# A fused mask and row maximum for each head of self-attention, and the order of one DMA queue at the start of cross attention

## The chip, the cores and the metric

The kernel runs on one core of a Trainium2 chip. Its engines are TensorE (PE; its weight loads are listed as PEld), VectorE (DVE), ScalarE (ACT), GpSimd (POOL) and SyncE (SP, which here only issues DMAs). Each engine works through its own queue in order and waits for semaphores that the others raise. The metric is the device time of one execution in microseconds; less is better.

## The reference

One decoder layer in fp32 on 8 batches of 112 tokens of width 512: self-attention with 16 heads of width 32 and a band mask, cross attention with 16 heads of width 128 to a context of 375 rows of width 256, and a mixture of 8 experts with two chosen for each token; each block is followed by a residual sum and a layer norm.

```python
q, k, v = x @ wq.T, x @ wk.T, x @ wv.T                     # 16 heads of 32
scores = einsum('bihd,bjhd->bhij', q, k) * scale
scores = where(idx[None, :] - idx[:, None] > 32, -inf, scores)
x = layernorm(x + (softmax(scores) @ v) @ wo.T)

q, k, v = x @ Wq, ctx @ Wk, ctx @ Wv                       # 16 heads of 128, ctx 375 x 256
x = layernorm(x + (softmax(rmsnorm(q) @ rmsnorm(k).T * scale) @ v) @ Wo)

x = layernorm(x + shared_ffn(x) + sum of the two chosen experts, weighed)
```

## The kernel before

Matrix products are kept at fp32 precision by splitting each operand into a high part (rounded) and a low part (the rest) and adding three products; names that end in `_hi` and `_lo` are these parts. ScalarE or GpSimd mostly makes the high part, VectorE or GpSimd the low one. All order is written by hand: each engine has a Python loop that emits its queue, and named semaphores tie the queues together.

**Self-attention** (`self_attention`) works in 32 units: 8 batches times 4 quads of four heads. A pipeline of 41 slots runs over them. In slot s, TensorE makes the scores of unit s (four products of 112 x 112 into four banks of `scores_ps`), then the output of unit s-3 (`o_ps`), then the transposed probabilities of unit s-2 (`probsT_ps`), and after these the projections, values and output products that the slot has been given. VectorE adds the mask to the scores of unit s into `masked` (L515), takes the row maximum (L519, `row_max`), later in the slot sums the exponentials of unit s-1 (L541) and inverts the sums (L544). GpSimd multiplies the probabilities of unit s-2 by these inverses (L374), then subtracts the row maximum of unit s (L393). ScalarE takes the exponential of unit s-1 (L446). TensorE may overwrite `scores_ps` once the mask of the unit before has been added (semaphore `masked_done`). `masked` and `row_max` have two buffers.

**Cross attention** (`cross_and_experts`) runs 64 units: 8 pairs of heads times 8 batches, one a slot, with a lag of several slots between the steps; a pair of heads is thus a period of eight slots, and its weights (`wq`, `wk`, `wv`, `wo`) are loaded once a period. The values are never formed: the probabilities are multiplied with the context itself in natural layout (`nat`, `context_of`, L1655 to L1660, into `c_ps`; semaphore `c_ready`) two slots behind the scores. In the first period each batch's context tile is loaded raw, split into its two parts in `nat` and stored to DRAM (`ctx_split`, `store_nat`); from the second period on the split tile is loaded back (`load_nat`), 750 KB for each batch, into one of two buffers. `load_nat` for unit u waits until unit u-2 has been multiplied. SyncE's queue issues all of this in program order. Between the stores of the first period and the first two reloads stand the load of the expert gate's weights and `clear(0)`, which sends zeros from `y_sb` to a third of the DRAM tensor `sorted_x`. GpSimd sets `y_sb` to zero in slot 10 (L1026, semaphore `consts_set`). GpSimd also adds an epsilon to the keys' mean squares once a slot (`xa_k_ms`, L1007) and in slots 4, 12, 20 and so on splits the query weights of the next pair (`wq_hi`, L81; `wq_lo`). The experts follow behind the last slot.

```python
# SyncE, behind the stores of the first period
sp.dma_start(gate_w, gateT); sp.dma_start(gate_b, ...)
sp.wait_ge(xs["consts_set"], 1)
clear(0)
sp.wait_ge(sem["nat_0_stored"], 16 * HALF)
sp.wait_ge(sem["nat_1_stored"], 16 * HALF)
load_nat(0, 0, B)
load_nat(1, 0, B + 1)
```

## Time and profile before

| | |
|---|---|
| three timed runs | 1151.48, 1157.84 and 1758.19 us, median 1157.84 |
| the profiled execution's own time | 1145.54 us |
| its span, first to last instruction | 1143.8 us |
| mean granted TensorE clock | 0.965 of full speed |
| PE busy | 1059.4 us (93%) |
| PEld busy | 938.6 us (82%) |
| DVE busy | 702.9 us (61%) |
| ACT busy | 528.1 us (46%) |
| POOL busy | 510.6 us (45%) |

The busy times are sums over the whole span; the engines work beside each other, so they don't add up to it. The remaining 1.7 us of the profiled execution lie outside the span. Self-attention's slots lie between about 25 us and 163 us, cross attention between 173 us and 870 us, the experts behind it.

### The profile page before, as it was taken

How to read it: one execution, taken by the hardware profiler on the slowest of the kernel's cores; microseconds unless marked ns; L12 is line 12 of the kernel's file. 1: busy time of each engine (PE TensorE's matmuls, PEld its weight loads, DVE VectorE, ACT ScalarE, POOL GpSimd, SP SyncE). 2: the span in 40 equal slices, each digit the busy share in tenths (PEclk: the TensorE clock that was granted, in tenths of full speed). 3: DMA queues.
4: the chain of work that ended last, by engine and by line, in shares of the span. 5: the costliest groups of instructions: out<-in, count | busy, mean ns of one | idle time of the engine just before them, and what ended most of it. 6: DMA issues, size and time to landing. Idle time of an engine off the chain costs nothing.

```text
span 1143.8 us, 20147 instructions
## 1 busy us (share of the span) xinstructions
PE 1059.4 (93%) x7134; PEld 938.6 (82%) x7134; DVE 702.9 (61%) x1218; ACT 528.1 (46%) x1034; POOL 510.6 (45%) x466
## 2 busy tenths in 40 slices
PE   6988867999499999999999999999988979999997
PEld 5855536899499999999999999999987857777786
DVE  4367873666267666666666666766786445445447
ACT  5344532564145444544554545454543325555520
POOL 0256662754153353353444534533464334444443
PEclk9988988999789999999999999999999989999999
DMA  8001003331322323323322322333320448999943
GB/s 294 36 29 55 2 1 82 127 139 61 129 90 109 102 89 110 105 101 110 105 97 101 117 105 76 116 122 99 139 74 16 183 180 330 380 392 378 348 124 113
DMA packets 44697, 153.45 MB, mean 134 GB/s; under 512 B 3705, under 2 KB 3705, under 8 KB 41569
## 3 DMA queue, kind: packets, MB, share of 16 engines
q1 hardware_dynamic: 42400, 145.38, 35.6%
q0 software_dynamic: 2240, 7.34, 1.9%
q8 instruction: 34, 0.56, 0.2%
q14 instruction: 23, 0.18, 0.0%
HBM read 130.04 MB, written 22.66 MB: 134 GB/s over the span
## 4 chain that ended last, share of the span: by engine, by line
PE 64%; issue 6%; POOL 6%; DVE 4%; ACT 2%; DMA 1%; another core or an unknown queue 1%; POOLq 0%; DVEq 0%; SPq 0%; ACTq 0%
PE ex_raw_ey_ps L1871 5%; PE xa_y_ps L86 4%; PE xa_y_ps L88 4%; PE xa_y_ps L87 4%; PE ex_raw_gu_ps L86 4%; PE ex_raw_gu_ps L88 4%; PE ex_raw_gu_ps L87 4%; PE xa_k_ps L86 3%; PE xa_k_ps L88 3%; PE xa_k_ps L87 3%; PE xa_c_ps L1660 3%; PE xa_c_ps L1655 3%; PE xa_c_ps L1656 3%; PE xa_turn_ps L1691 3%; PE xa_y_ps L1640 2%
## 5 line engine op out<-in xcount | busy, mean ns | idle before, releaser
L1007 POOL TENSOR_TENSOR xa_k_ms<-xa_k_ss,xa_sum_eps 125x6 f32<-125x6 f32 x64 | 12.9, 201 | 276.5 <-DVE xa_k_ss L1308 276.5
L1293 DVE TENSOR_TENSOR xa_kT_lo<-xa_turn_ps,xa_kT_hi 128x750 fp32r<-128x750 f32 x63 | 59.2, 940 | 122.7 <-ACT xa_kT_hi L1113 122.7
L1022 POOL TENSOR_TENSOR xa_probs<-xa_probs,xa_inv_sum 112x750 f32<-112x750 f32 x63 | 97.9, 1554 | 63.5 <-DVE xa_inv_sum L1342 63.5
L86 PE MATMUL xa_k_ps<-land_xa_wk_hi,land_xa_ctx 128*125 128x256 f32 x384 | 113.9, 297 | 2.8 <-PEq L205 1.7
L1655 PE MATMUL xa_c_ps<-xa_probsT_hi,xa_nat 125*128 125x224 f32 x384 | 93.7, 277 | 18.8 <-DMA xa_nat<-ctx_split 16.1
L88 PE MATMUL xa_k_ps<-land_xa_wk_lo,land_xa_ctx 128*125 128x256 f32 x384 | 111.1, 289 | 0.0
L87 PE MATMUL xa_k_ps<-land_xa_wk_hi,land_xa_ctx 128*125 128x256 f32 x384 | 111.1, 289 | 0.0
L1656 PE MATMUL xa_c_ps<-xa_probsT_hi,xa_nat 125*128 125x224 f32 x384 | 93.5, 277 | 0.0
L1655 PEld LDWEIGHTS xa_c_ps<-xa_probsT_hi,xa_nat 125*128 125x128 f32 x384 | 74.5, 194 | 20.0 <-DMA xa_nat<-ctx_split 16.3
L1010 POOL TENSOR_TENSOR xa_k_inv<-xa_k_ms,neg_half 125x6 f32<-125x6 f32 x64 | 84.9, 1326 | 8.4 <-POOL xa_k_ms L1007 6.7
L1135 ACT ACTIVATE xa_probs<-xa_scores_ps,xa_bias,xa_q_scale 112x375 f32<-112x375 f32 x126 | 82.7, 662 | 8.5 <-DVE xa_bias L1318 5.6
L1109 ACT ACTIVATE xa_k_sq<-xa_k_ps 125x512 f32<-125x512 f32 x64 | 38.3, 598 | 104.6 <-PE xa_k_ps L88 104.6
L1129 ACT CAST xa_probsT_hi<-xa_turn_ps 125x672 fp32r<-125x672 f32 x62 | 44.7, 721 | 80.0 <-PE xa_turn_ps L1733 80.0
L86 PEld LDWEIGHTS xa_k_ps<-land_xa_wk_hi,land_xa_ctx 128*125 128x125 f32 x384 | 74.8, 195 | 6.0 <-issue 3.1
L87 PEld LDWEIGHTS xa_k_ps<-land_xa_wk_hi,land_xa_ctx 128*125 128x125 f32 x384 | 74.9, 195 | 2.6
L1656 PEld LDWEIGHTS xa_c_ps<-xa_probsT_hi,xa_nat 125*128 125x128 f32 x384 | 74.6, 194 | 0.4
L88 PEld LDWEIGHTS xa_k_ps<-land_xa_wk_lo,land_xa_ctx 128*125 128x125 f32 x384 | 74.8, 195 | 0.0
L1288 DVE TENSOR_TENSOR xa_cT_lo<-xa_c_ps,xa_cT_hi 128x448 fp32r<-128x448 f32 x61 | 37.9, 621 | 53.1 <-ACT xa_cT_hi L1104 53.1
L1308 DVE TENSOR_REDUCE xa_k_ss<-xa_k_sq 125x6 f32<-125x768 f32 x64 | 60.8, 951 | 13.7 <-ACT xa_k_sq L1117 13.7
L1660 PE MATMUL xa_c_ps<-xa_probsT_lo,xa_nat 125*128 125x224 f32 x384 | 65.4, 280 | 1.3 <-DVE xa_probsT_lo L1324 1.3
L393 POOL TENSOR_TENSOR sa_masked<-sa_masked,sa_row_max 112x448 f32<-112x448 f32 x32 | 30.9, 966 | 78.8 <-DVE sa_row_max L519 78.8
L1104 ACT CAST xa_cT_hi<-xa_c_ps 128x448 fp32r<-128x448 f32 x61 | 32.5, 533 | 68.7 <-PE xa_c_ps L1660 68.7
(324 smaller groups left out, 3300.9 us busy)
## 6 DMA issues: line engine op xcount, KB each, us to landing
xa_nat<-ctx_split SPq DMA_DIRECT2D x56, 750.0 KB
ex_raw_raw<-in_w_units SPq DMA_DIRECT2D x15, 1408.0 KB, 7.9
ex_raw_raw<-in_w_units SPq DMA_DIRECT2D x15, 768.0 KB
land_ex_raw<-in_w_units SPq DMA_DIRECT2D x8, 1408.0 KB, 8.9
land_ex_raw<-in_w_units SPq DMA_DIRECT2D x8, 768.0 KB, 8.1
ctx_split<-xa_nat SPq DMA_DIRECT2D x8, 750.0 KB
sorted_x<-ex_raw_y_sb SPq DMA_DIRECT2D x7, 768.0 KB, 10.6
ex_raw_x_nat<-sorted_x SPq DMA_DIRECT2D x21, 256.0 KB, 8.7
```

What stands on the lines that cost most here:

```text
L86: pe.matmul(out, st_hi, mv_hi, start=first, stop=False)
L87: pe.matmul(out, st_lo, mv_hi, start=False, stop=False)
L88: return pe.matmul(out, st_hi, mv_lo, start=False, stop=last)
L1010: pool.tensor_tensor(k_inv[0:KT, :], k_ms[0:KT, :], env["neg_half"][0:KT, 0:2 * KT_N], ALU.pow).then_inc(sem["kinv_done"], 1)
L1022: pool.tensor_tensor(probs[0:T, u % 2], probs[0:T, u % 2], inv_sum[0:T, u % 2, :].unsqueeze(2).broadcast_to([T, 2, KV]), ALU.mult).then_in ...
L1135: act.activation(probs[0:T, u % 2, h, :], scores_ps[0:T, h, 0:KV], ACT.Exp, bias=bias[0:T, u % 2, h:h + 1], scale=q_scale[0:T, u % B // HA ...
L1293: dve.tensor_tensor(kT_lo[:, :, 0:KV], turn_ps[:, :, 0:KV], kT_hi[:, :, 0:KV].bitcast(F32), ALU.subtract).then_inc(sem["kT_lo_done"], 1)
L1308: dve.tensor_reduce(k_ss[0:KT, :], k_sq[0:KT, :].rearrange("p (a d) -> p a d", d=XA_DH), AX_X, ALU.add).then_inc(sem["kss_done"], 1)
L1655: pe.matmul(c_view[:, c], nat[0:KT, u % 2, 0, at], probsT_hi[0:KT, :, cols], start=(t == 0), stop=False)
L1656: pe.matmul(c_view[:, c], nat[0:KT, u % 2, 1, at], probsT_hi[0:KT, :, cols], start=False, stop=False)
L1660: mm = pe.matmul(c_view[:, c], nat[0:KT, u % 2, 0, at], probsT_lo[0:KT, :, cols], start=False, stop=(t == KT_N - 1))
L1871: mm = pe.matmul(ey_ps[:, n % 2, :], hT[:, c * P:(c + 1) * P], raw[u % RING][:, w], start=(c == 0), stop=(c == HC - 1))
```

## The change

**First part.** For each of the four heads of a unit VectorE executes one fused instruction (`tensor_tensor_reduce`): it adds mask and scores of 112 columns, writes the sum to `masked`, and gives the row's maximum to one column of `row_max`. It takes the place of the addition and the reduction over four heads. The semaphore `masked_done` goes; TensorE's next scores and GpSimd's subtraction wait for the fourth `max_ready` of the unit.

**Second part.** In SyncE's queue the first reload of a split context tile stands in front of the gate's loads, the second behind these, and `clear(0)` behind both. Each reload waits for the stores of its own buffer alone.

```diff
-                    wait(pool, "max_ready", u + 1)
+                    wait(pool, "max_ready", QUAD * (u + 1))
...
                     wait(dve, "scores_ready", u + 1)
                     wait(dve, "exp_done", u - 1)
-                    dve.tensor_tensor(masked[0:T, u % 2], scores_ps[0:T, :, 0:T], mask[0:T],
-                                      ALU.add).then_inc(sem["masked_done"], 1)
-                    wait(dve, "masked_done", u + 1)
                     wait(dve, "shifted_done", u - 1)
-                    dve.tensor_reduce(row_max[0:T, u % 2, :], masked[0:T, u % 2], AX_X, ALU.max).then_inc(sem["max_ready"], 1)
+                    for r in range(QUAD):
+                        dve.tensor_tensor_reduce(out=masked[0:T, u % 2, r, :], in0=scores_ps[0:T, r, 0:T], in1=mask[0:T, r, :], scale=1.0,
+                                                 scalar=LOWEST, op0=ALU.add, op1=ALU.max,
+                                                 accum_out=row_max[0:T, u % 2, r:r + 1]).then_inc(sem["max_ready"], 1)
...
-                    wait(pe, "masked_done", u)
+                    wait(pe, "max_ready", QUAD * u)
...
+            sp.wait_ge(sem["nat_0_stored"], 16 * HALF)
+            load_nat(0, 0, B)
             sp.dma_start(gate_w, gateT).then_inc(xs["gate_loaded"], 16)
             sp.dma_start(gate_b, gate_bias.partition_broadcast(P)).then_inc(xs["gate_loaded"], 16)
+            sp.wait_ge(sem["nat_1_stored"], 16 * HALF)
+            load_nat(1, 0, B + 1)
             sp.wait_ge(xs["consts_set"], 1)
             clear(0)
-            sp.wait_ge(sem["nat_0_stored"], 16 * HALF)
-            sp.wait_ge(sem["nat_1_stored"], 16 * HALF)
-            load_nat(0, 0, B)
-            load_nat(1, 0, B + 1)
```

VectorE's queue from the end of the third slot of self-attention into the fourth, before:

```order
L541 TENSOR_REDUCE sa_row_sum<-sa_probs 112x4 [waits sa_exp_done]
L544 RECIPROCAL sa_inv_sum<-sa_row_sum 112x4 [waits sa_sum_ready]
L515 TENSOR_TENSOR sa_masked<-sa_scores_ps,sa_mask 112x448 [waits sa_exp_done,sa_scores_ready]
L519 TENSOR_REDUCE sa_row_max<-sa_masked 112x4 [waits sa_shifted_done,sa_masked_done]
L536 TENSOR_TENSOR sa_oT_lo<-sa_o_ps,sa_oT_hi 128x112 [waits sa_oT_hi_done]
```

The same place after the change; ISA is the fused instruction, and each is followed by a second row that writes one column of `row_max`:

```order
L542 TENSOR_REDUCE sa_row_sum<-sa_probs 112x4 [waits sa_exp_done]
L545 RECIPROCAL sa_inv_sum<-sa_row_sum 112x4 [waits sa_sum_ready]
L518 ISA sa_masked,sa_row_max<-sa_scores_ps,sa_mask 112x112 [waits sa_shifted_done,sa_exp_done,sa_scores_ready]
L518 ISA sa_row_max 112x1
L518 ISA sa_masked,sa_row_max<-sa_scores_ps,sa_mask 112x112
```

Two rows have become four pairs, of which the first and the start of the second are shown; the row of `sa_oT_lo` follows behind the fourth as it did behind the two. The wait for `shifted_done` stands at the first.

SyncE's queue from behind the last store of the first period to the first weights of the loop, before (`xa_nat<-ctx_split` is a reload, `sorted_x<-ex_raw_y_sb` the zeros):

```order
L872 DMA ex_raw_gate_w<-in_gateT 128x32
L873 DMA ex_raw_gate_b<-in_gate_bias 128x8
L854 DMA sorted_x<-ex_raw_y_sb 128x3x512 [waits ex_consts_set]
L845 DMA xa_nat<-ctx_split 125x2x768 [waits xa_c_ready,xa_nat_1_stored,xa_nat_0_stored]
L845 DMA xa_nat<-ctx_split 125x2x768 [waits xa_c_ready]
L880 UNCONDITIONAL_BRANCH
L880 ISA
L851 ISA [waits xa_first_wq_lo_done]
L851 DMA land_xa_wq_raw<-in_w_pairs 128x1024
L851 ISA [waits xa_first_wk_lo_done]
L851 DMA land_xa_wk_raw<-in_w_pairs 128x512
```

The same stretch after the change:

```order
L846 DMA xa_nat<-ctx_split 125x2x768 [waits xa_c_ready,xa_nat_0_stored]
L875 DMA ex_raw_gate_w<-in_gateT 128x32
L876 DMA ex_raw_gate_b<-in_gate_bias 128x8
L846 DMA xa_nat<-ctx_split 125x2x768 [waits xa_c_ready,xa_nat_1_stored]
L855 DMA sorted_x<-ex_raw_y_sb 128x3x512 [waits ex_consts_set]
L881 UNCONDITIONAL_BRANCH
L881 ISA
L852 ISA [waits xa_first_wq_lo_done]
L852 DMA land_xa_wq_raw<-in_w_pairs 128x1024
L852 ISA [waits xa_first_wk_lo_done]
L852 DMA land_xa_wk_raw<-in_w_pairs 128x512
```

The first reload has moved ahead of three transfers and the wait for `ex_consts_set`, the second ahead of the zeros and that wait; the query and key weights stand directly behind the zeros.

## Rows read from the trace of the kernel before

**Rows 1.** Waits of TensorE, 300 to 860 us: total us, times, longest us.

```profile
PE xa_c_ps L1655 <- DMA xa_nat<-ctx_split: 16.1, 1, 16.1
```

**Rows 2.** Chain of waits, 288 to 304 us: start us, us, what.

```profile
289.64 0.47 POOL ex_raw_y_sb L1026
...
290.13 0.40 SPq L854
...
290.65 12.25 DMA xa_nat<-ctx_split
```

**Rows 3.** SyncE's queue in order of time: start us, us, DMA issue.

```profile
257.49 10.68 SPq L840 DMA_DIRECT2D ctx_split<-xa_nat  x2
...
268.79 0.57 SPq L873 DMA_DIRECT2D ex_raw_gate_b<-in_gate_bias  x1
```

**Rows 4.** TensorE in order of time: start us, us, instruction, idle before and releaser.

```profile
267.02 0.50 PE L1660 MATMUL xa_c_ps<-xa_probsT_lo,xa_nat 125*128 125x224 f32 x3
...
279.14 0.50 PE L1660 MATMUL xa_c_ps<-xa_probsT_lo,xa_nat 125*128 125x224 f32 x3
...
302.95 0.55 PE L1655 MATMUL xa_c_ps<-xa_probsT_hi,xa_nat 125*128 125x224 f32 x1 [16.13 <-DMA xa_nat<-ctx_split]
```

**Rows 5.** Waits, 60 to 175 us (self-attention): total us, times, longest us.

```profile
DVE sa_masked L515 <- PE sa_scores_ps L621: 14.3, 16, 1.8
...
PE sa_probsT_ps L639 <- POOL sa_probs L374: 12.4, 12, 1.9
...
PE sa_scores_ps L621 <- DVE sa_masked L515: 0.5, 1, 0.5
```

**Rows 6.** GpSimd in order of time, three periods of eight slots.

```profile
285.29 0.20 POOL L1007 TENSOR_TENSOR xa_k_ms<-xa_k_ss,xa_sum_eps 125x6 f32<-125x6 f32 x1 [5.93 <-DVE xa_k_ss L1308]
...
339.14 0.20 POOL L1007 TENSOR_TENSOR xa_k_ms<-xa_k_ss,xa_sum_eps 125x6 f32<-125x6 f32 x1 [6.12 <-DVE xa_k_ss L1308]
...
389.55 0.20 POOL L1007 TENSOR_TENSOR xa_k_ms<-xa_k_ss,xa_sum_eps 125x6 f32<-125x6 f32 x1 [5.93 <-DVE xa_k_ss L1308]
...
403.44 1.89 POOL L81 TENSOR_TENSOR land_xa_wq_hi<-land_xa_wq_raw,zero 128x1024 fp32r<-128x1024 f32 x1
...
422.07 0.20 POOL L1007 TENSOR_TENSOR xa_k_ms<-xa_k_ss,xa_sum_eps 125x6 f32<-125x6 f32 x1 [5.16 <-DVE xa_k_ss L1308]
...
472.48 0.20 POOL L1007 TENSOR_TENSOR xa_k_ms<-xa_k_ss,xa_sum_eps 125x6 f32<-125x6 f32 x1 [5.93 <-DVE xa_k_ss L1308]
...
503.43 0.21 POOL L1007 TENSOR_TENSOR xa_k_ms<-xa_k_ss,xa_sum_eps 125x6 f32<-125x6 f32 x1 [3.58 <-DVE xa_k_ss L1308]
```

**Rows 7.** DMA issues, 289 to 304 us: count, KB, us to landing.

```profile
land_xa_wq_raw<-in_w_pairs SPq DMA_DIRECT2D x1, 512.0 KB, 17.1
```

**Rows 8.** DMA issues, 375 to 425 us.

```profile
land_xa_wq_raw<-in_w_pairs SPq DMA_DIRECT2D x1, 512.0 KB, 10.6
```

**Rows 9.** VectorE in order of time, one self-attention slot.

```profile
106.07 0.62 DVE L515 TENSOR_TENSOR sa_masked<-sa_scores_ps,sa_mask 112x448 f32<-112x448 f32 x1 [0.93 <-PE sa_scores_ps L621]
106.73 0.62 DVE L519 TENSOR_REDUCE sa_row_max<-sa_masked 112x4 f32<-112x448 f32 x1
107.27 0.26 DVE L536 TENSOR_TENSOR sa_oT_lo<-sa_o_ps,sa_oT_hi 128x112 fp32r<-128x112 f32 x1
107.45 0.61 DVE L541 TENSOR_REDUCE sa_row_sum<-sa_probs 112x4 f32<-112x448 f32 x1
108.09 0.18 DVE L544 RECIPROCAL sa_inv_sum<-sa_row_sum 112x4 f32<-112x4 f32 x1
```

**Rows 10.** One line of VectorE: duration ns min, median, max; first, last start us.

```profile
L1411 DVE MATCH_VALUE_LOAD ex_raw_top_i<-ex_raw_top_v,ex_raw_chosen x7: 72/73/92, 891.2 to 892.1; 128x8 f32 x7
```

**Rows 11.** Page, costliest groups: busy us, mean ns, idle before.

```profile
L1135 ACT ACTIVATE xa_probs<-xa_scores_ps,xa_bias,xa_q_scale 112x375 f32<-112x375 f32 x126 | 82.7, 662 | 8.5 <-DVE xa_bias L1318 5.6
L1109 ACT ACTIVATE xa_k_sq<-xa_k_ps 125x512 f32<-125x512 f32 x64 | 38.3, 598 | 104.6 <-PE xa_k_ps L88 104.6
```

**Rows 12.** SyncE's queue in order of time, start of cross attention.

```profile
173.48 0.69 SPq L836 DMA_DIRECT2D xa_nat_raw<-in_ctx_nat  x2
```

More of the change, by code:

```diff
@@ L200, in self_attention @@
     N = QUADS * B
+    LOWEST = -3.0e38
     SLOTS = N + 9
@@ L231, in self_attention @@
         names = """x_loaded ctx_loaded wo_loaded xT_hi_done xT_lo_done wv_hi_done wv_lo_done consts_set ctx_hi_done ctx_lo_done
-            wo_hi_done wo_lo_done v_ready v_copied proj_ready proj_copied scores_ready masked_done max_ready shifted_done
+            wo_hi_done wo_lo_done v_ready v_copied proj_ready proj_copied scores_ready max_ready shifted_done
             sum_ready exp_done inv_ready probs_done probsT_ready probsT_copied o_ready oT_hi_done oT_lo_done y_ready
```

## The prediction

> **What bounds the kernel now.** I read the per-engine waits first, then the chain of work that ended last around the longest wait, then the queues that meet there, and last the self-attention stage on VectorE. From 300 us to 860 us one wait stands out on TensorE: the first product with the reloaded context tile stands 16.1 us for a DMA, and no other product does [rows 1]. The chain shows why. GpSimd clears a scratch tile at 289.64, behind its normalisation of the probabilities; SyncE, which had been waiting for that clear, then sends the zeros at 290.13 and only after them the two tile loads at 290.65; the load takes 12.25 us [rows 2]. SyncE's queue had been free of its other work since 268.79 + 0.57 = 269.4 [rows 3]. The load itself needs only that seven context products are done, and the seventh ends at 267.02 + 0.50 = 267.5 [rows 4]. So the load starts some 23 us later than it could, and TensorE pays 16.13 of these, from 302.95 - 16.13 = 286.82 on [rows 4].
>
> In self-attention no single engine is full. TensorE waits 12 times for normalised probabilities, 12.4 us in all, and VectorE waits 16 times for scores, 14.3 us in all [rows 5]: the two take turns, and VectorE's share of the turn is what the other half of the change touches.
>
> **The loads in front.** After the change SyncE issues the first load right behind the last store, whose issue ends at 257.49 + 10.68 = 268.2 [rows 3]: say 268.3. With the same 12.25 us that it takes now beside three other transfers [rows 2], it lands at 280.6, 6.2 us before TensorE wants it at 286.8. Its cover is thus the context products of slots 9 and 10. The two gate loads move behind it; their first reader is GpSimd in the next slot, more than 20 us on, so they cost nothing. The second load waits for the eighth product, which ends at 279.14 + 0.50 = 279.6 [rows 4], and then has until the product after the stalled one: with 12.25 us it lands at 291.9, and the stalled product will then only just have ended. The zeros still wait for GpSimd's clear, at 290.1, which does not depend on the stall. What they now block is the query weights and all behind them.
>
> What the stall is worth is more than its 16.13 us, since the pipeline around it also has to start up again. The same work comes back every eight slots, so I price it by GpSimd's rows of one statistic (k_ms) from slot 10 to slot 13 of the period: 339.14 - 285.29 = 53.85 us with the stall; 422.07 - 389.55 = 32.52 one period later; 503.43 - 472.48 = 30.95 two periods later [rows 6]. Both later periods run the same instructions without the stall. So the gain is 53.85 - 32.52 = 21.3 us at least and 53.85 - 30.95 = 22.9 us at most. I take **-21.3**, the period next to it. It reaches the end of the kernel, because TensorE has no other long wait for a DMA up to 860 us [rows 1], and the expert weights' loads are started by the attention's own progress, so they move along.
>
> What is late next is the query weights of the following head pair. GpSimd splits them 403.44 - 389.55 = 13.89 us after slot 10's statistic one period later [rows 6], so after the change it wants them at 285.29 + 13.89 = 299.2. SyncE issues them right behind the zeros, at about 290.6. Their landing took 17.1 us here with two tile loads directly ahead, and 10.6 us one period later [rows 7, 8]. 10.6 gives 301.2, 2.0 us late, and GpSimd's lateness in that slot goes to TensorE undamped. With both tile loads already landed less is ahead of them than in either case, so the cost lies between 0 and 2.0 us; I take **+1.0**.
>
> **The mask and the maximum.** Removed in each of 32 slots: one 448-wide addition out of PSUM (0.62 us) and one 448-wide maximum (0.62 us). From the start of the first to the start of the next instruction the pair takes 107.27 - 106.07 = 1.20 us [rows 9]. Added: four instructions of 112 columns a slot, each of which the compiled program shows as two on VectorE: the sweep, and one that writes the maximum into a single column. The trace of before has neither, so I bound them. Below: the nearest sweep is the 112-wide subtraction out of PSUM, 107.45 - 107.27 = 0.18 us to the next start [rows 9]; the nearest instruction that moves next to no data is the value load of the index search, 0.073 us [rows 10]. Together 4 x 0.253 = 1.01 us, so 0.19 us less than now. Above: the full durations with no overlap, 0.26 for the subtraction and 0.18 for the reciprocal of four columns [rows 9]: 4 x 0.44 = 1.76 us, 0.56 more than now. The only accumulated output in this trace is ScalarE's: 375 columns with a row sum take 662 ns, while 512 columns without one take 598 [rows 11], so such an output is not free there.
>
> On the path: each of TensorE's 12 waits for probabilities stands behind one reciprocal on VectorE, which stands behind that slot's pair, and in some cases behind the pair of the slot before. So 0.19 less a slot gives at most 12 x 0.19 = 2.3 us back (the slot before is then set by the scores, not by VectorE), and 0.56 more costs up to 2 x 12 x 0.56 = 13.4 us. As the subtraction shows that a next instruction starts before the last has ended (107.45 is before 107.53), I trust the lower end more, and as the new instruction is in no row I give nothing for it: **0**, with -2.3 and +13.4 kept for the range.
>
> The Trainium skill (VectorE: DVE Perf Modes, sections "The DRAIN you can't avoid" and "Rules for kernel authors") speaks against this half: the next instruction does not start until the pipe is empty, fusing brings nothing by itself, and the count of instructions is what to keep small; here two become eight. By that rule the slot would cost the upper end. The trace disagrees on the start: the row sum begins 0.08 us before the subtraction in front of it has ended [rows 9].
>
> Two waits change hands. GpSimd's subtraction and TensorE's next scores now wait for the fourth maximum. TensorE's waited until now for the addition alone, half a microsecond sooner; queued behind it are the output product and the transposes. But TensorE stood for that addition only once, 0.5 us in all [rows 5], and the transposes behind it wait for GpSimd anyway, so I cost this at nothing; without that cover it would be about 0.6 us a slot.
>
> **Rivals.** (1) *VectorE pays for the split*: the upper end holds, +13.4 us at most, some +8 typically (half of the waits stand behind two slots); with -21.3 and +1.0 the time is about 12 us under now. For it: eight instructions for two, and an operation of its own kind. Against it: the overlap of two instructions there [rows 9]. (2) *The query weights become the wait*: they land after 17.1 us as here, at 307.7, 8.5 us late, and the net is about -13 us. For it: the zeros stand directly ahead; against it: the 17.1 had two tile loads ahead. (3) *The loads don't get out early enough*: the first tile's store, or the queue behind it, holds the load until the stall is back in part; 1145 at worst, net 0. For it: the last store goes out only just before it; against it: 6.2 us of slack. (4) *Slower than before*: one new instruction for 112 columns costs as much as one of 448 does now and more, because its start, not its width, is the price. Then VectorE sets the pace in all 32 slots; its 14.3 us of waiting are used up first. The break-even with -21.3 is at (21.3 + 14.3) / 32 = 1.11 us more a slot, 0.58 us a head. At 0.75 us a head the slot grows by 1.80 us: 32 x 1.80 - 14.3 - 21.3 = +22 us, some 1168. For it: nothing in the trace shows this operation; against it: the 112-wide subtraction takes 0.26 [rows 9].
>
> **How the numbers follow.** -21.3 + 1.0 + 0 = -20.3 us. Against the profiled execution's own 1145.5 us this is 1125.2. Two of the three timed runs, 1151.48 and 1157.84, stand 6 and 12 above the profiled one; I carry the smaller distance over and give **1131** for a timed run. Chances: forecast 0.65, rival 1 0.16, rival 2 0.08, rival 3 0.06, rival 4 0.05. The range: below, -22.9 - 2.3 = -25.2 with no distance carried over is 1120, less 4 us for the scatter between runs: 1116. Above, rivals 1 and 2 (net -12) on a run of 1157.84 give 1146; I stop at 1147, which leaves out rival 4 and most of 3. Two per cent, about what a measurement of this kernel can tell from no change, is 23 us: the lower part of the forecast passes it (22.9 + 2.3), so about half of 0.65 lies near the line and I give 0.34 to faster, 0.63 to within, 0.03 to slower.
>
> **What the profile of the changed kernel would show.** The 16.1 us wait gone, or under 1 us, and the stretch from slot 10 to slot 13 at 31 to 33 us. The first tile load issued near 268 and the zeros still near 290. The split of the query weights about 14 us after slot 10's statistic; later by more than 1 us is rival 2. On VectorE the start of the first sweep to the start of the subtraction at 1.0 to 1.2 us; near 1.8 is rival 1. The first load of cross attention, now at 173.48 [rows 12], within 3 us of that. It would be wrong if a sweep is much dearer than any row here, or if the wait reappears under another transfer's name.

## The result, and the profile after

| | before | after |
|---|---|---|
| median of 10 timed executions, us | 1151.31 | 1123.94 |
| all but one of each, us | 1145.01 to 1157.84 | 1120.98 to 1127.6 |
| ratio | | 0.9769, 95% interval 0.9739 to 0.9799 |
| the profiled execution's own time, us | 1145.54 | 1121.16 |
| its span, us | 1143.8 | 1119.4 |

The changed kernel is faster by 2.3%, some 26 us; one execution of each (1758.19 and 2499.93) stands far apart from its others and is left out of the second line and of the ratio. On the chip of the last experiments the same kernel gave 0.9757 [0.9725, 0.979].

Where the profiled 24.4 us come from follows from the starts of two kinds of rows in both traces: the first sweep of each self-attention slot on VectorE (32 slots) and GpSimd's statistic k_ms of each cross-attention slot (numbered from 0, as in [rows 6]).

| stretch | before | after | difference |
|---|---|---|---|
| start to the first sweep | 25.46 | 26.71 | +1.25 |
| first to last slot's sweep | 153.17 - 25.46 = 127.71 | 146.62 - 26.71 = 119.91 | -7.80 |
| last sweep to k_ms of slot 0 | 179.24 - 153.17 = 26.07 | 173.72 - 146.62 = 27.10 | +1.03 |
| slot 0 to slot 10 | 285.29 - 179.24 = 106.05 | 281.68 - 173.72 = 107.96 | +1.91 |
| slot 10 to slot 13 | 53.85 [rows 6] | 314.79 - 281.68 = 33.11 | -20.74 |
| slot 13 to the end of the span | 804.66 | 804.61 | -0.05 |

The loads' stretch did what the forecast said. A second gain, in self-attention, is larger than its bound of 2.3 us, and some 3 us of it are given back before slot 10. SyncE's queue of after in order of time, which answers to [rows 3] and to the issues of [rows 2], with the first load in front of the gate loads, the second behind them, and the zeros (sorted_x) and the query weights after:

```profile
263.81 0.75 SPq L841 DMA_DIRECT2D ctx_split<-xa_nat  x1
264.67 0.76 SPq L846 DMA_DIRECT2D xa_nat<-ctx_split  x1
...
276.10 0.76 SPq L846 DMA_DIRECT2D xa_nat<-ctx_split  x1
286.51 0.41 SPq L855 DMA_DIRECT2D sorted_x<-ex_raw_y_sb  x1
287.30 0.37 SPq L852 DMA_DIRECT2D land_xa_wq_raw<-in_w_pairs  x1
```

TensorE's longest waits of after, 300 to 860 us (total us, times, longest us), where [rows 1] had 16.1 for a DMA. No DMA is left among them:

```profile
PE xa_y_ps L1641 <- DVE xa_oT_lo L1347: 2.9, 6, 0.9
PE xa_c_ps L1656 <- ACT xa_probsT_hi L1130: 1.8, 2, 0.9
```

GpSimd of after in order of time, slots 10 to 13, against [rows 6]. The split of the query weights comes 296.15 - 281.68 = 14.47 us behind slot 10's statistic and shows no idle time in front of it (no bracket), so the weights were there:

```profile
281.68 0.20 POOL L1008 TENSOR_TENSOR xa_k_ms<-xa_k_ss,xa_sum_eps 125x6 f32<-125x6 f32 x1 [5.93 <-DVE xa_k_ss L1309]
...
296.15 1.90 POOL L81 TENSOR_TENSOR land_xa_wq_hi<-land_xa_wq_raw,zero 128x1024 fp32r<-128x1024 f32 x1
...
314.79 0.20 POOL L1008 TENSOR_TENSOR xa_k_ms<-xa_k_ss,xa_sum_eps 125x6 f32<-125x6 f32 x1 [5.17 <-DVE xa_k_ss L1309]
```

Their landing, from the DMA issues of after between 255 and 300 us (count, KB, us to landing), took 5.3 us instead of 17.1 [rows 7]:

```profile
land_xa_wq_raw<-in_w_pairs SPq DMA_DIRECT2D x1, 512.0 KB, 5.3
```

```profile
105.06 0.28 DVE L518 CUSTOM_DVE_ANT_0 sa_masked<-sa_scores_ps,sa_mask 112x112 f32<-112x112 f32 x1 [1.49 <-PE sa_scores_ps L622]
105.26 0.08 DVE L518 DVE_READ_ACCUMULATOR2_ANT sa_row_max<- 112x1 f32 x1
105.26 0.27 DVE L518 CUSTOM_DVE_ANT_0 sa_masked<-sa_scores_ps,sa_mask 112x112 f32<-112x112 f32 x1
105.45 0.08 DVE L518 DVE_READ_ACCUMULATOR2_ANT sa_row_max<- 112x1 f32 x1
...
105.84 0.08 DVE L518 DVE_READ_ACCUMULATOR2_ANT sa_row_max<- 112x1 f32 x1
105.84 0.27 DVE L537 TENSOR_TENSOR sa_oT_lo<-sa_o_ps,sa_oT_hi 128x112 fp32r<-128x112 f32 x1
```

Read the starts, not the durations: a read starts together with the next sweep, so it takes no turn of its own, and a head costs 105.26 - 105.06 = 0.20 us. From the first sweep to the subtraction it is 105.84 - 105.06 = 0.78 us, against 1.20 in [rows 9]: 0.42 us less a slot. The waits of after between 60 and 175 us, against [rows 5]:

```profile
DVE sa_masked L518 <- PE sa_scores_ps L622: 17.0, 15, 2.2
...
PE sa_probsT_ps L640 <- POOL sa_probs L375: 11.4, 13, 1.8
...
PE sa_scores_ps L622 <- DVE sa_row_max L518: 1.7, 2, 1.5
```

TensorE's waits for probabilities, from which the prediction worked out what a shorter pair can give, went from 12.4 to 11.4 us only. That row alone doesn't account for 7.8 us. The first load of cross attention came 173.48 - 168.16 = 5.32 us earlier than in [rows 12]:

```profile
168.16 0.68 SPq L837 DMA_DIRECT2D xa_nat_raw<-in_ctx_nat  x2
```

### The profile page after: what moved, and what is told of

Read it like the earlier page. It is cut to its first block, busy times and chain, and to the rows that moved or that the text cites. A ratio compares the mean times of both kernels' runs of the same rounds, so it can differ in the third digit from the quotient of the medians.

```text
span 1119.4 us, 20310 instructions
## 1 busy us (share of the span) xinstructions
PE 1052.1 (94%) x7134; PEld 933.2 (83%) x7134; DVE 692.1 (62%) x1410; ACT 528.3 (47%) x1034; POOL 510.8 (46%) x466
## 4 chain that ended last, share of the span: by engine, by line
PE 66%; POOL 6%; issue 5%; DVE 4%; ACT 2%; another core or an unknown queue 1%; POOLq 0%; DVEq 0%; ACTq 0%
PE ex_raw_ey_ps L1872 5%; PE xa_y_ps L86 5%; PE xa_y_ps L88 5%; PE xa_y_ps L87 5%; PE ex_raw_gu_ps L86 4%; PE ex_raw_gu_ps L88 4%; PE ex_raw_gu_ps L87 4%; PE xa_k_ps L86 4%; PE xa_k_ps L88 3%; PE xa_k_ps L87 3%; PE xa_c_ps L1661 3%; PE xa_turn_ps L1692 3%; PE xa_c_ps L1657 3%; PE xa_c_ps L1656 3%; PE xa_y_ps L1641 3%
## 5 line engine op out<-in xcount | busy, mean ns | idle before, releaser
L1309 DVE TENSOR_REDUCE xa_k_ss<-xa_k_sq 125x6 f32<-125x768 f32 x64 | 60.8, 950 | 13.4 <-ACT xa_k_sq L1118 13.4
L1315 DVE TENSOR_REDUCE xa_row_max<-xa_scores_ps 112x2 f32<-112x750 f32 x63 | 58.5, 929 | 0.0
```

What stands on the lines that cost most here:

```text
L1309: dve.tensor_reduce(k_ss[0:KT, :], k_sq[0:KT, :].rearrange("p (a d) -> p a d", d=XA_DH), AX_X, ALU.add).then_inc(sem["kss_done"], 1)
L1315: dve.tensor_reduce(row_max[0:T, u % 2, :], scores_ps[0:T, :, 0:KV], AX_X, ALU.max).then_inc(sem["max_done"], 1)
```

## The experiments

The theory: the two parts are separate gains, the stall worth some 20 us and VectorE's shorter pair some 5 us, which counts in those slots in which VectorE's work is what the slot lasts. The rivals: the parts share one gain; the earlier maximum counts, not VectorE's time; and, after the first four runs, that half of the second gain is TensorE's clock. The results together; the kernel before was run again on each chip, and the ratio is against those runs. The brackets hold the 95% interval. The loads alone and the changed kernel were run and traced a second time.

| kernel | median (range), us | ratio to before [95%] |
|---|---|---|
| loads alone | 1130.76 (1125.52 to 1137.55) | 0.983 [0.9796, 0.9863] |
| one instruction a head alone | 1141.69 (1139.08 to 1151.92) | 0.9945 [0.9916, 0.9975] |
| changed, VectorE held behind the maximum | 1127.39 (1125.49 to 1131.14) | 0.9815 [0.9787, 0.9842] |
| changed, VectorE held ahead of it | 1126.2 (1123.79 to 1131.38) | 0.9807 [0.9777, 0.9837] |
| changed, second load behind | 1125.19 (1124.31 to 1128.64) | 0.98 [0.9773, 0.9827] |
| loads alone, fillers in all slots | 1128.65 (1126.17 to 1132.49) | 0.9826 [0.98, 0.9853] |
| common maximum | 1122.34 (1117.32 to 1124.28) | 0.9779 [0.9751, 0.9806] |
| common maximum as ScalarE's bias | 1126.21 (1118.28 to 1129.41) | 0.9806 [0.977, 0.9841] |
| loads alone, fillers in two of four slots | 1131.48 (1127.43 to 1135.01) | 0.9798 [0.9767, 0.983] |
| loads alone, again | 1134.05 (1129.3 to 1138.82) | 0.9838 [0.9807, 0.987] |
| common maximum, fillers in two of four | 1125.68 (1120.94 to 1129.65) | 0.9745 [0.971, 0.9781] |
| changed, again | 1125.57 (1123.24 to 1128.51) | 0.9757 [0.9725, 0.979] |

### Each part alone

The loads alone: the kernel before, with this and nothing of self-attention.

```diff
+            sp.wait_ge(sem["nat_0_stored"], 16 * HALF)
+            load_nat(0, 0, B)
             sp.dma_start(gate_w, gateT).then_inc(xs["gate_loaded"], 16)
             sp.dma_start(gate_b, gate_bias.partition_broadcast(P)).then_inc(xs["gate_loaded"], 16)
+            sp.wait_ge(sem["nat_1_stored"], 16 * HALF)
+            load_nat(1, 0, B + 1)
```

> The kernel before with the second part of the change alone: the two tile loads stand in front, the mask and the maximum are as before. Theory (the gain is the loads' stall, priced by the stretch of GpSimd's statistic from slot 10 to slot 13, plus a smaller share of self-attention): -20 to -21 us against the kernel before, the stretch near 33 us, the first load of cross attention near 173.5 as before. Rival (the two parts share one gain): close to the whole -26 us. Rival (the loads bring less and self-attention more): -15 us or less.

Measured: ratio 0.983, and 0.017 x 1150.57 = 19.6 us less; the second time 0.9838 (18.7 us). Slot 10 to slot 13 takes 325.32 - 292.19 = 33.13 us. The rival of one shared gain falls. One expected number was missed: the profiled execution's first load of cross attention came at 180.29, not near 173.5. Its self-attention took 132.29 us from the first sweep to the last, where the same code took 127.71 in the kernel before. TensorE's clock, below, bears on this.

The other part alone: the four instructions a head and their counts, and the loads where they were.

```diff
-                    dve.tensor_tensor(masked[0:T, u % 2], scores_ps[0:T, :, 0:T], mask[0:T],
-                                      ALU.add).then_inc(sem["masked_done"], 1)
...
-                    dve.tensor_reduce(row_max[0:T, u % 2, :], masked[0:T, u % 2], AX_X, ALU.max).then_inc(sem["max_ready"], 1)
+                    for r in range(QUAD):
+                        dve.tensor_tensor_reduce(out=masked[0:T, u % 2, r, :], in0=scores_ps[0:T, r, 0:T], in1=mask[0:T, r, :], scale=1.0,
+                                                 scalar=LOWEST, op0=ALU.add, op1=ALU.max,
+                                                 accum_out=row_max[0:T, u % 2, r:r + 1]).then_inc(sem["max_ready"], 1)
```

> The kernel before with the first part alone: one instruction a head for mask and maximum, the loads stay behind the zeros. Theory (self-attention gets shorter by 0.42 us on VectorE in each of about 12 slots that wait for it, and this reaches the end): -4 to -6 us, the first load of cross attention near 168, the wait for the reloaded tile still 16 us. Rival (what self-attention gives is lost again where cross attention begins, as 1.9 us of it were lost between its first and second slot): -3 us or less, with the first load of cross attention near 168 all the same. Rival (0, as the prediction had it): the first load of cross attention near 173 and no gain.

Measured: 0.0055 x 1150.57 = 6.3 us less, just beyond the theory's 4 to 6, with an interval from 2.9 to 9.7. The interval alone would hardly part this from the rival's 3 us or less; the trace does: slot 10's statistic comes at 278.96, which is 285.29 - 278.96 = 6.33 us sooner than before, so nothing is lost on the way. The first load of cross attention came at 167.12. The stall stands as before, only earlier. TensorE in order of time, the product with the reloaded tile, against [rows 4]:

```profile
296.73 0.55 PE L1656 MATMUL xa_c_ps<-xa_probsT_hi,xa_nat 125*128 125x224 f32 x1 [16.24 <-DMA xa_nat<-ctx_split]
```

So the stall moves with the pipeline and doesn't swallow what self-attention gives. 19.6 + 6.3 = 25.9 us, and the two together measured 26.6: within their intervals the parts add up.

### VectorE's time or the maximum's

A maximum of 448 columns over the constant mask, into a spare tile that nobody reads, was added in each slot, once behind the four instructions and once ahead of them.

```diff
+                    dve.tensor_reduce(spare[0:T, u, :], mask[0:T], AX_X, ALU.max)
```

> The changed kernel with one more maximum of 448 columns on VectorE in each of the 32 slots, over the constant mask into a spare tile that nobody reads, right behind the four new instructions: VectorE is held about 0.55 us longer a slot, the maximum itself is not later. Theory (what counts is VectorE's time ahead of the reciprocal, in about 12 of the slots): +6 to +7 us against the changed kernel, which is 12 times 0.55. Rival (what counts is when the maximum reaches GpSimd): 0 to +1 us. Rival (every slot counts): +17 us.

> The changed kernel with the same further maximum of 448 columns over the constant mask, but ahead of the four new instructions (behind the wait for the scores): VectorE is held about 0.55 us longer a slot and the maximum is later by as much. Theory (VectorE's time ahead of the reciprocal): +6 to +7 us, the same as with the instruction behind. Rival (the earlier maximum is what counts): +6 us or more here and nothing with it behind. Rival (every slot counts): +17 us.

Measured against the changed kernel, by the ratios to before: (0.9815 - 0.9769) x 1150.57 = +5.3 us behind, (0.9807 - 0.9769) x 1150.57 = +4.4 us ahead, on different chips and each with an interval of some 4 us to both sides. Within these intervals it costs as much behind the maximum as ahead of it, so it is VectorE's time that counts; the rival of the earlier maximum falls, and so does the one of every slot (+17). In the traces the sweeps' stretch grew from 119.91 to 128.31 and 128.03 us, more than the time did; part of this is put down to TensorE's clock, below. In the steady part, from slot 18 on, one interval of each four grows by the whole 0.53, from 3.11 to 3.64 us, and the others by 0 to 0.2. Which one, VectorE of the changed kernel shows in order of time:

```profile
110.78 0.28 DVE L518 CUSTOM_DVE_ANT_0 sa_masked<-sa_scores_ps,sa_mask 112x112 f32<-112x112 f32 x1 [0.48 <-PE sa_scores_ps L622]
...
111.57 0.68 DVE L526 TENSOR_TENSOR resid<-resid,sa_y_ps 128x512 f32<-128x512 f32 x1
112.17 0.68 DVE L138 TENSOR_TENSOR xT_lo<-sa_proj_ps,xT_hi 128x512 fp32r<-128x512 f32 x1
112.77 0.38 DVE L537 TENSOR_TENSOR sa_oT_lo<-sa_o_ps,sa_oT_hi 128x224 fp32r<-128x224 f32 x1
113.06 0.61 DVE L542 TENSOR_REDUCE sa_row_sum<-sa_probs 112x4 f32<-112x448 f32 x1
113.71 0.18 DVE L545 RECIPROCAL sa_inv_sum<-sa_row_sum 112x4 f32<-112x4 f32 x1
113.89 0.28 DVE L518 CUSTOM_DVE_ANT_0 sa_masked<-sa_scores_ps,sa_mask 112x112 f32<-112x112 f32 x1
```

In this slot VectorE also adds the residual and splits a projected tile, and the next slot's sweep at 113.89 stands directly behind the reciprocal with no bracket: VectorE is full. In the other slots of these four the sweep waits for scores, and a longer or shorter pair changes mostly that wait. That row with no bracket is what the prediction should have looked for. The trace of before has it as well, on 11 of the 31 sweeps behind the first one; VectorE of before in order of time, the slot of the same kind:

```profile
119.11 0.18 DVE L544 RECIPROCAL sa_inv_sum<-sa_row_sum 112x4 f32<-112x4 f32 x1
119.30 0.63 DVE L515 TENSOR_TENSOR sa_masked<-sa_scores_ps,sa_mask 112x448 f32<-112x448 f32 x1
```

### The second load

```diff
-            sp.wait_ge(sem["nat_1_stored"], 16 * HALF)
-            load_nat(1, 0, B + 1)
             sp.wait_ge(xs["consts_set"], 1)
             clear(0)
+            sp.wait_ge(sem["nat_1_stored"], 16 * HALF)
+            load_nat(1, 0, B + 1)
```

> The changed kernel with only the first tile load in front; the second stands behind the zeros again. Theory (the stall came from the first load alone): the second is issued near 287.5, the product that reads it is due near 293, so it has 6 us; a tile load took 12.25 us beside three other transfers, and alone it may take about half: 0 to +6 us against the changed kernel, and the stretch of the statistic from slot 10 to slot 13 at 33 to 39 us. Rival (both had to move): the stall comes back one slot later with most of its 16 us, +12 us or more. Rival (the second's place is free): 0, stretch 33.

Measured: 0.98, (0.98 - 0.9769) x 1146.98 = +3.6 us against the changed kernel on another chip, which the intervals don't separate. The trace does: slot 10 to slot 13 takes 321.54 - 281.89 = 39.65 us, 6.5 more than in the changed kernel. TensorE of this kernel in order of time:

```profile
300.00 0.55 PE L1656 MATMUL xa_c_ps<-xa_probsT_hi,xa_nat 125*128 125x224 f32 x1 [6.28 <-DMA xa_nat<-ctx_split]
```

The load behind the zeros is issued at 287.24 and TensorE goes on at 300.00. So both loads had to move, but not with the rival's 12 us: the first alone would have left 6.5 of the 20.7 us, about a third, which is the theory's upper edge.

### TensorE's clock

Before and after differ in one more column of self-attention: the granted clock. Three stretches of one row each, 85 to 115 us (busy us and counts of PE, PEld, DVE, ACT, POOL, then the clock, DMA share, GB/s), of the kernel before, of after, and of the loads alone the second time:

```profile
85.00:115.00 30.00, 26.23 (x208) 17.60 (x208) 23.52 (x53) 14.19 (x31) 18.53 (x21) 0.83 0.15 53
```

```profile
85.00:115.00 30.00, 25.05 (x240) 16.64 (x240) 24.60 (x123) 16.55 (x36) 21.36 (x24) 1.00 0.15 53
```

```profile
85.00:115.00 30.00, 25.81 (x210) 17.09 (x210) 23.17 (x52) 13.39 (x30) 18.85 (x20) 0.83 0.14 53
```

1.00 is the upper level (2.4 GHz), 0.50 the lower (1.2 GHz), and a value between is a mean over both. What it does is seen in TensorE's rows of the kernel before, in order of time: behind a wait of 1.28 us for probabilities the next scores take 0.73 instead of 0.46 us, and the next transposes 1.00 instead of 0.60.

```profile
100.61 0.46 PE L621 MATMUL sa_scores_ps<-sa_kT,sa_qT 32*112 32x112 f32 x8
...
102.68 0.60 PE L639 MATMUL sa_probsT_ps<-ident,sa_probs 112*112 112x112 f32 x4 [1.28 <-POOL sa_probs L374]
...
105.27 0.73 PE L621 MATMUL sa_scores_ps<-sa_kT,sa_qT 32*112 32x112 f32 x8
...
106.46 1.00 PE L639 MATMUL sa_probsT_ps<-ident,sa_probs 112*112 112x112 f32 x4
```

After, in the same part of self-attention, has waits of 0.87 and 0.68 us there, and all its scores take 0.46:

```profile
98.81 0.60 PE L640 MATMUL sa_probsT_ps<-ident,sa_probs 112*112 112x112 f32 x4 [0.87 <-POOL sa_probs L375]
100.45 0.46 PE L622 MATMUL sa_scores_ps<-sa_kT,sa_qT 32*112 32x112 f32 x8
101.92 0.60 PE L640 MATMUL sa_probsT_ps<-ident,sa_probs 112*112 112x112 f32 x4 [0.68 <-POOL sa_probs L375]
104.53 0.46 PE L622 MATMUL sa_scores_ps<-sa_kT,sa_qT 32*112 32x112 f32 x8
```

To tell cause from company, TensorE was given work in its waits, with VectorE's old pair: four transposes of the constant mask ahead of the real ones, which overwrite them. First in all slots:

```diff
-                    wait(pe, "probs_done", u + 1)
                     wait(pe, "probsT_copied", u)
+                    for r in range(QUAD):
+                        pe.transpose(probsT_ps[0:T, r * T:(r + 1) * T], mask[0:T, r, :], ident[0:T, 0:T])
+                    wait(pe, "probs_done", u + 1)
```

> The kernel with the loads in front and mask and maximum as before, plus four further transposes of the constant mask on TensorE in each slot, just ahead of its wait for the probabilities; nobody reads what they write, the real ones overwrite it. They take about 0.36 us at full clock and lie in waits that average 1.0 us where there is one. Theory (half of what self-attention gained is TensorE's clock, which in the slots between 85 and 115 us stands at 0.62 to 0.83 in the kernel before and at 1.00 in the changed one, behind stalls of TensorE): the clock stands near 1.00 there, the two long intervals between slots get 1 us shorter each, and the time is 2 to 3 us below that of the loads alone (-22 us or more against the kernel before). Rival (the clock is no part of it, only VectorE's shorter interval is): 0 to +6 us against the loads alone, since the fillers cost 0.36 us in the slots without a wait.

Measured: 0.9826, 20.0 us below before, like the loads alone (19.6): as time, nothing, and the stretch takes 128.02 us. The clock stands at 1.00 from 95 us on, but in the slots without a wait the interval grows from 3.33 to 3.71 and from 2.39 to 2.77. The two long intervals of the expectation, 6.24 and 5.64 us, are 4.07 and 4.09 here; but the loads alone, run again (below), had 4.40 and 4.10 at the same places with no filler, so little of that drop can be put down to the fillers. So the fillers were put into two of four slots only (with `s % 4 < 2`), those with the waits, and run beside the two kernels to compare with.

> The loads in front, mask and maximum as before, and four further transposes of the constant mask on TensorE, this time only in the two of four slots in which TensorE stands for the probabilities (slots 0 and 1 of each four). With them in every slot the clock stood at 1.00 from 95 us on, but the slots without a wait grew by 0.38 us each. Theory (the clock is the other half of self-attention's gain): the clock is held as with all fillers, the slots without a wait keep 3.33 and 2.40 us, first to last sweep takes about 124 us against 128 with all fillers, 132 with the loads alone and 120 in the changed kernel, and the time is 3 to 6 us below the loads alone. Rival (the fillers of the other two slots were what held the clock): first to last sweep at 128 us or more, the time as with the loads alone.

> The loads alone a second time, as the partner of the kernel with the fillers on the same chip: -20 us against the kernel before. Theory of the clock: its granted clock between 85 and 115 us lies below 0.9 again. Rival (the low clock there was chance in the first execution): it stands near 1.00, and first to last sweep takes 124 us or less without any filler.

> The changed kernel itself on the chip of these three: -26 us against the kernel before, about 4 to 6 us below the loads alone; first to last sweep near 120 us and the clock between 85 and 115 us near 1.00. Rival (the first execution's clock was chance): first to last sweep at 123 us or more with a clock below 0.9 there.

Measured on one chip, with the stretch from the first to the last slot's sweep: loads alone 127.95 us and 1134.05 us in time, with the fillers 125.06 and 1131.48, changed 122.26 and 1125.57. The stretch of the kernel with the fillers, 85 to 115 us:

```profile
85.00:115.00 30.00, 26.76 (x257) 17.98 (x255) 26.08 (x58) 16.08 (x35) 20.57 (x22) 1.00 0.15 53
```

and its TensorE rows, where the fillers stand ahead of a wait that is now 0.55 us, and the next scores take 0.46:

```profile
100.68 0.60 PE L638 MATMUL sa_probsT_ps<-ident,sa_mask 112*112 112x112 f32 x4
101.83 0.59 PE L641 MATMUL sa_probsT_ps<-ident,sa_probs 112*112 112x112 f32 x4 [0.55 <-POOL sa_probs L374]
103.89 0.46 PE L621 MATMUL sa_scores_ps<-sa_kT,sa_qT 32*112 32x112 f32 x8
```

With VectorE untouched and more work on TensorE, the clock is held and the stretch is 2.9 us shorter, with the fillers' own time in it. That is one execution each, but all three executions with the old pair and no filler lie above it (127.71, 127.95 and 132.29). From the loads alone to the changed kernel it is 127.95 - 122.26 = 5.7 us here, with a clock of 0.94 in the changed kernel's second execution, and 127.95 - 119.91 = 8.0 us with its first, where the clock was 1.00. So the clock is between a third and a half of self-attention's gain, and the rest is VectorE's own time. The rest can be priced: 9 of the 31 intervals between sweeps are 0.36 to 0.42 us shorter in the first execution of the changed kernel than with these fillers, both at a clock of 1.00, and 9 x 0.41 = 3.7. The traces show this; the time, 2.6 us below the loads alone with overlapping ranges, agrees but doesn't prove it, and is less than the 3 to 6 expected.

Of the other numbers expected, 125.06 came for about 124; the loads alone had 0.83 again, as told; the changed kernel's second execution lies between its theory (1.00 and 120 us) and its rival (below 0.9 and 123 us or more), and shows that the clock differs between executions of one kernel.

The two kernels with VectorE held bear on the same point. They have the new instructions, but their clock between 85 and 115 us is 0.83 in both, as with the old pair, and TensorE's waits for probabilities are 13.4 and 13.2 us instead of 11.4. Without that hold the four executions of self-attention with the new instructions had 0.94 to 1.00. So it is not the kind of instruction that the clock follows but VectorE's time, which comes to TensorE as waits; and with the hold, intervals of 3.08 and 3.53 us of the changed kernel's first execution became 4.59 and 4.99, more than the 0.53 that the hold itself takes. The excess is put down to the clock here; it was not priced apart.

### Further along the same way

A common maximum: one instruction of 448 columns for the four heads; the softmax stays the same whichever number is subtracted from a row.

```diff
-                    for r in range(QUAD):
-                        dve.tensor_tensor_reduce(out=masked[0:T, u % 2, r, :], in0=scores_ps[0:T, r, 0:T], in1=mask[0:T, r, :], scale=1.0,
...
+                    dve.tensor_tensor_reduce(out=masked[0:T, u % 2], in0=scores_ps[0:T, :, 0:T], in1=mask[0:T], scale=1.0,
+                                             scalar=LOWEST, op0=ALU.add, op1=ALU.max,
+                                             accum_out=row_max[0:T, u % 2, 0:1]).then_inc(sem["max_ready"], 1)
```

> The changed kernel with one instruction of 448 columns for the four heads of a slot instead of four of 112; the maximum is common to the four heads, which leaves the softmax as it is. Theory (VectorE's interval ahead of the reciprocal counts in about 8 slots): the pair takes 0.55 to 0.6 us instead of 0.78, 8 times 0.2 is -1.6 us against the changed kernel, about -28 us against the kernel before. Rival (one instruction over four banks of PSUM is no quicker than four): 0. Rival (TensorE's clock, now near full, was the last of it): 0.

VectorE of this kernel in order of time, a full slot: 109.59 - 109.04 = 0.55 us from the sweep to the next instruction, instead of 0.78.

```profile
109.04 0.62 DVE L517 CUSTOM_DVE_ANT_0 sa_masked<-sa_scores_ps,sa_mask 112x448 f32<-112x448 f32 x1 [0.56 <-ACT sa_probs L447]
109.59 0.08 DVE L517 DVE_READ_ACCUMULATOR2_ANT sa_row_max<- 112x1 f32 x1
109.59 0.68 DVE L525 TENSOR_TENSOR resid<-resid,sa_y_ps 128x512 f32<-128x512 f32 x1
...
111.92 0.62 DVE L517 CUSTOM_DVE_ANT_0 sa_masked<-sa_scores_ps,sa_mask 112x448 f32<-112x448 f32 x1
```

The full slot's interval falls by as much, from 3.11 to 111.92 - 109.04 = 2.88 us, and the stretch to 117.20 us. In time it is 0.9779 against 0.9769 and 0.9757 of the changed kernel: nothing to be told apart.

The same with the accumulated minimum of the negated, scaled scores as the exponential's bias, and without GpSimd's subtraction:

```diff
-                    pool.tensor_tensor(masked[0:T, u % 2], masked[0:T, u % 2],
-                                       row_max[0:T, u % 2, :].unsqueeze(2).broadcast_to([T, QUAD, T]),
-                                       ALU.subtract).then_inc(sem["shifted_done"], 1)
...
-                    act.activation(probs[0:T, u % 3], masked[0:T, u % 2], ACT.Exp, scale=SA_SCALE).then_inc(sem["exp_done"], 1)
+                    act.activation(probs[0:T, u % 3], masked[0:T, u % 2], ACT.Exp, bias=row_max[0:T, u % 2, 0:1], scale=-1.0).then_inc(sem["exp_done"], 1)
```

> As the kernel with one instruction of 448 columns and a common maximum, and GpSimd's subtraction of the maximum is left out: the accumulated output, with its sign turned, is the bias of ScalarE's exponential. The softmax stays as it is. Theory (the turn from scores to normalised probabilities sets the pace, and GpSimd's 0.94 us and one hand-over fall out of it): TensorE's waits for probabilities, 11.4 us in the changed kernel, go to under 4, and the time is 6 to 11 us below the changed kernel, -33 to -38 us against the kernel before. Rival (VectorE's time sets the pace, not the turn): -1 to -3 us against the changed kernel.

The theory of the turn falls clearly. Between 85 and 115 us GpSimd is busy for 12.79 us instead of 21.36, TensorE's waits for probabilities stay at 11.5 us, the full slot's interval is 2.88 as with the subtraction, and the stretch 117.40. GpSimd and the hand-overs have slack; VectorE's time sets the full slot. The time, 0.9806, is no better than the changed kernel's.

Last, the common maximum and the fillers in two of four slots together, both as above:

> The kernel with one instruction of 448 columns and a common maximum, with the fillers of the two slots added. Theory (VectorE's interval and the clock are all there is): both gains together, but the clock from 85 us on is full already, so only what is left between 70 and 80 us and behind 140 us can come: 0 to -2 us against the one with a common maximum, -2 to -4 us against the changed kernel. Rival (a common maximum is worth nothing in time): the same as the changed kernel.

Measured 0.9745 and 1125.68 us, beside 1125.57 of the changed kernel on the same chip: the same. No version beats the changed kernel measurably, though three have 2 to 5 us less between the first and the last sweep. Part of that is gone at the start of cross attention. From slot 0 to slot 5, GpSimd's statistic takes 55.01 us in the kernel before and 55.04 with the loads alone (again), but 56.90 and 59.16 in the two executions of the changed kernel, 57.08 with the common maximum, 59.20 with the bias, 62.24 with the common maximum and fillers. The kernels with VectorE held take 54.92 and 54.93, 2 us less than the changed kernel's first execution, which is part of why their time grew less than their stretch. TensorE's rows in order of time, the 16 products with the squared queries, first of the kernel before and then of after:

```profile
187.58 1.70 PE L1640 MATMUL xa_y_ps<-ones,xa_q_sq 128*112 128x1 f32 x16 [1.97 <-DVE xa_qT_lo L1273]
```

```profile
182.67 3.12 PE L1641 MATMUL xa_y_ps<-ones,xa_q_sq 128*112 128x1 f32 x16 [1.97 <-DVE xa_qT_lo L1274]
```

Behind the same wait of 1.97 us the same 16 products take 1.42 us longer. The granted clock is 0.50 in after from 178.7 to 188.7 us, and 1.00 in before from 179.2 to 189.2 us, with 0.66 in the 5 us behind. That self-attention ended sooner is not the reason by itself: the fused part alone reaches slot 0 sooner still, at 172.89 instead of 173.72, with the same code up to there, and takes 55.00 us with the clock at 1.00 for the first 10 us; and the loads alone with fillers in all slots, which reach it at 179.34, take 61.07. What makes the clock fall there was not tried and stays open.

## Why the prediction was right or wrong

**The loads in front: right, in size too.** -21.3 was priced by the same stretch one period later. The profile gives 33.11 us for it, -20.74; the part alone measured -19.6 and -18.7 us with intervals of some 4 us. The stall is gone, the load went out right behind the last store (264.67), and the zeros followed at 286.51; both are 3.6 us earlier than told, as is slot 10's statistic (281.68 for 285.29), since self-attention was shorter. That the second load had to move as well was shown by the run with it behind the zeros: 6.28 us of stall.

**The query weights: the term of +1.0 was not there.** The price was taken from landings with tile loads ahead of them or on the way (17.1 and 10.6 us). They landed after 5.3 us, with both tile loads by then in place and only the zeros directly ahead, and the split never waited. Rival 2 falls with it.

**The mask and the maximum: the step that failed.** It gave 0, with -2.3 as the lowest, and the part is worth -6.3 us alone and -7.8 us in the profiled stretch. Three things in it were off. The price of an instruction: I added the read of the maximum to each head as 0.073 us, and it runs beside the next sweep; the eight instructions take 0.78 us, not 1.01 to 1.76, and the sweeps start 0.20 us apart, near the 0.18 of the lower end. The Trainium skill (VectorE: DVE Perf Modes, "Rules for kernel authors") says not to fuse for speed and to keep the count of instructions small; the trace doesn't bear that out, as eight instructions took 0.42 us less than two. Of the Trainium skill's section "The DRAIN you can't avoid" (VectorE: DVE Perf Modes) the prediction used the rule and not its exception, that a next instruction which is not held back starts earlier. The exception agrees with the trace, where a sweep starts 0.20 us after one that takes 0.27. The place where it counts: I took TensorE's 12 waits for probabilities, and wrote that no engine is full in self-attention. The sum of these waits hardly moved; what counts are the slots in which VectorE is full, one in four in the steady part. It counted in 9 intervals, 9 x 0.41 = 3.7 us; that 12 x 0.42 = 5.0 would have been near is luck, as the slots are others. And TensorE's clock had no term at all; by the run with fillers (2.9 us) it is between a third and a half of the gain.

**The waits that change hands: priced at nothing, and small.** TensorE's scores wait for the maximum 1.7 us in all, against 0.5 for the addition; the loads alone, run again with the old pair, had 1.3, so the difference can't be put down to the change.

**The signs to look for.** The wait is gone, the stretch at 33.11 is at the upper end of its 31 to 33, the first load and the zeros came as told but for the 3.6 us, and the split 0.6 us later than its 13.89 us without waiting for the weights. Two signs did not come: the pair on VectorE at 0.78, under its 1.0 to 1.2, and cross attention's first load 5.3 us before 173.48 where within 3 us was told. Both point to the failed step.

**The sum and the chances.** -20.3 was forecast and -24.4 profiled. That these are close is partly luck: of the sum, self-attention's 7.8 us were missing, and so were 1.25 + 1.03 + 1.91 = 4.2 us given back ahead of and behind it. The distance of 6 us from a profiled to a timed run, carried over from before, was 1123.94 - 1121.16 = 2.8 us. The time, 1123.94, is inside 1116 to 1147, but the likeliest class was within 2% (0.63), and the measured 2.3% lies beyond that. The range held because its lower end was built from the loads' upper bound and the scatter, not because the second part was understood. All four rivals fell; the fourth clearly: a head costs 0.20 us where it needed 0.58.

## What to carry to other kernels

A stall that a queue's order makes can be priced by the same rows one period later (here -21.3 for -20.74), and each load behind the blocking wait is asked by itself when it is wanted. For an engine that seems to have slack on average, look in each slot of the period for the instruction that starts right behind the one before it with no wait: there its time counts in full, and elsewhere it counted here for little. And where TensorE waits in many small pieces, read the granted clock beside the waits, since a shorter wait can be worth more than its own length.

## What the runs showed of the hardware

- The same 512 KB of weights landed after 17.1 us with two tile loads directly ahead, and after 5.3 us with only the zeros directly ahead.
- Four useless transposes in two of four slots held TensorE's clock at 1.00 between 85 and 115 us where it stood at 0.83, and self-attention's stretch was 2.9 us shorter with them, not longer.
- One code took 127.71, 127.95 and 132.29 us for the same stretch of self-attention in three executions, with a clock of 0.83, 0.83 and 0.77 between 85 and 115 us. Of the 8.2 us between the spans of the last two (1127.6 and 1135.8, the same kernel), 4.3 lie in this stretch.
